# Score groups of all pairs in one software pipeline over five periods, all three counts on ScalarE, the residual added by matmul

## The diff under test

A group now passes through five periods, one for each group that is counted. Period (k, g) makes the scores of the group two ahead, takes the maxima and the first guess of the next, makes all three counts of its own on ScalarE, runs the last pass, exponentials, masks and the product with the values for the one before, and divides for the one two before. `smallest_kept` is cut in two at tile 7, with the first new guess between. Guess state has a copy for each group. The input bias enters the token matmul as a row, and projection bias and residual enter `project` as two more matmuls, for which GpSimd keeps a copy of the transposed input; GpSimd's three additions for them are gone. The flag for repairs is read by VectorE from PSUM.

```diff
+            def keep_h0t(k):
+
+                pool.wait_ge(h0t_ok, 2 * k + 2)
+                if positive(k):
+                    pool.wait_ge(att_ok, 2 * k)
+                pool.sem_inc(passed, 1)
+                pool.tensor_copy(h0oA[:], h0tA[:])
+                pool.tensor_copy(h0oB[:], h0tB[:]).then_inc(h0o_ok, 1)
...
+            def period(k, kk, g):
+                if g == 1:
+                    if pair_ok(kk + 1):
+                        ln2(k + 1)
+                    if pair_ok(kk):
+                        keep_h0t(k)
+                if g == 2 and pair_ok(kk - 1):
+                    lnA(k - 1)
+                if is_group(kk, g, 2):
+                    q_masked(*group_at(k, g, 2))
+                if g == 1:
+                    if pair_ok(kk + 2):
+                        ln1(k + 2)
+                    if pair_ok(kk - 2):
+                        scatter(k - 2)
...
-            def counts(g, v, tiles):
-
-                need(v)
-                for t in range(tiles):
...
-                                               ALU.add, accum_out=cur[0:R, 1, t:t + 1]))
...
+            def next_guess(k, g, nth):
+
+                dve.wait_ge(cnt_ok, 3 * (GROUPS * k + g) + nth)
+                need(tick(dve.tensor_scalar(cur[:, g, 1, :], bal[:, g, :], -0.5, TOK / 2, ALU.mult, ALU.add)))
...
                     need(tick(dve.tensor_tensor(new[:], new[:], sb_[:], ALU.mult)))
...
+            def smallest_kept(g, tiles, done):
+
+                first, last = tiles[0], tiles[-1]
+                for t in range(first, last + 3):
...
+            def period(k, kk, g):
+                if g == 0:
+                    kept[:] = 0, 0
+                if is_group(kk, g, -2):
+                    divided(*group_at(k, g, -2))
+                if is_group(kk, g, -1):
+                    done = {}
+                    smallest_kept(group_at(k, g, -1)[1], range(0, HALF_TILES), done)
+                if is_group(kk, g):
+                    next_guess(k, g, 1)
+                if is_group(kk, g, -1):
+                    kept[0] = threshold(smallest_kept(group_at(k, g, -1)[1], range(HALF_TILES, TILES), done))
+                if is_group(kk, g, 1):
+                    dve.wait_ge(s_evac, n_of(*group_at(k, g, 1), 0) + 1)
+                    dve.sem_inc(calm, 1)
+                    for j in range(SLOTS):
+                        kept[1] = maxima(*group_at(k, g, 1), j)
+                if is_group(kk, g):
+                    next_guess(k, g, 2)
+                if is_group(kk, g, 1):
+                    first_guess(group_at(k, g, 1)[1], kept[1])
+                if is_group(kk, g, -1):
+                    repair(*group_at(k, g, -1), kept[0])
+                    dve.wait_ge(e_ok, group_ok(*group_at(k, g, -1)))
+                    dve.sem_inc(passed, 1)
+                    masks(group_at(k, g, -1)[1])
+                if is_group(kk, g):
+                    next_guess(k, g, 3)
+                if g == 0:
+                    if pair_ok(kk - 2):
+                        gate_mix(k - 2)
+                    if pair_ok(kk + 1):
+                        dve.wait_ge(y_evac, 2 * (k + 1) + 2)
+                        dve.sem_inc(passed, 1)
+                        ln(h0, st2, mv2, ln2_stats)
+                if g == 1:
+                    if pair_ok(kk - 1):
+                        dve.wait_ge(att_ok, 2 * (k - 1) + 2)
+                        dve.sem_inc(passed, 1)
+                        ln(att, stA, mvA, lnA_stats)
+                    if pair_ok(kk - 2):
+                        place(k - 2, kk - 2)
+                    if pair_ok(kk + 2):
+                        ln1(k + 2)
+                if g == 2 and pair_ok(kk - 1):
                     gate_top(k - 1)
...
-            def signs_of(k, g, nth, t0):
-
-                act.wait_ge(guess_ok, 2 * (GROUPS * k + g) + nth)
+            def signs_of(k, g, nth):
+
+                act.wait_ge(guess_ok, 3 * (GROUPS * k + g) + nth)
                 v = []
-                for t in range(t0, TILES):
+                for t in range(TILES):
                     R = rows_of(t)
                     if len(v) > 1:
                         act.wait_ge(act_c, v[-2])
...
+            def period(k, kk, g):
+                if g == 0:
                     taken[0] = 0
+                if is_group(kk, g):
+                    signs_of(k, g, 1)
+                if g == 0 and pair_ok(kk - 2):
+                    act.wait_ge(dm_ok, k - 1)
+                    act.activation(e2[:], dm[:], ACT.Exp).then_inc(e2_ok, 1)
+                if g != 1:
+                    if is_group(kk, g, 1):
+                        values(group_at(k, g, 1)[1])
+                    if is_group(kk, g, 2):
+                        prep(*group_at(k, g, 2))
+                if is_group(kk, g, -1):
+                    exps(*group_at(k, g, -1))
+                if is_group(kk, g):
+                    signs_of(k, g, 2)
+                if g == 1:
+                    if pair_ok(kk - 1):
+                        attended(k - 1)
+                    if pair_ok(kk - 2):
+                        placed(k - 2)
+                    if is_group(kk, g, 1):
+                        values(group_at(k, g, 1)[1])
+                    if pair_ok(kk + 1):
+                        transposed(h0tA, h0tB, h0t_ok, (h0o_ok, k + 1) if pair_ok(kk) else None)
+                    if is_group(kk, g, 2):
+                        prep(*group_at(k, g, 2))
+                if g == 0 and pair_ok(kk + 1):
+                    tok1(k + 1, (1,))
+                if g == 2 and pair_ok(kk + 2):
+                    tok1(k + 2, (0,))
+                if is_group(kk, g):
+                    signs_of(k, g, 3)
+                if g == 2 and pair_ok(kk - 1):
                     transposed(h1tA, h1tB, h1t_ok)
                     bank = ma_take()
                     act.activation(lg[:], bank[0:BT, 0:NB * EX].rearrange("p (b e) -> p b e", e=EX),
                                    ACT.Copy).then_inc(lg_ok, 1)
+                for j in range(SLOTS):
+                    if is_group(kk, g, -1):
+                        pt_copy(*group_at(k, g, -1), j)
+                    if is_group(kk, g, 2):
+                        s_copy(*group_at(k, g, 2), j)
...
                     pe.wait_ge(ma_free, free.now())
                     for b in range(2):
+                        dst = bank[0:BT, b * EMB:(b + 1) * EMB]
+                        pe.matmul(dst, ones_row[:], cv_row[:], start=True, stop=False)
                         for c in range(NC):
-                            ins = pe.matmul(bank[0:BT, b * EMB:(b + 1) * EMB], xT[:, c, b * BT:(b + 1) * BT],
-                                            w_tok[:, CH * (c % 2) + c // 2, :], start=(c == 0), stop=(c == NC - 1))
-                    ma_done(ins, y_evac, 2 * k + i + 1)
+                            ins = pe.matmul(dst, xT[:, c, b * BT:(b + 1) * BT],
...
             def project(k):
                 pe.wait_ge(ot_ok, GROUPS * k + GROUPS)
+                pe.wait_ge(h0o_ok, k + 1)
                 for im in range(2):
                     bank = ma_wait()
                     for hf in range(2):
                         tok = slice(hf * BT, (hf + 1) * BT)
                         dst = bank[0:BT, hf * EMB:(hf + 1) * EMB]
                         half = slice(64 * im, 64 * im + 64)
+                        own = slice((2 * im + hf) * BT, (2 * im + hf + 1) * BT)
                         pe.matmul(dst, ot[:, im, tok], wpA[:], start=True, stop=False)
-                        ins = pe.matmul(dst, ot[half, 2, tok], wpC[half, :], start=False, stop=True)
-                    ma_done(ins, att_ok, 2 * k + im + 1)
+                        pe.matmul(dst, ot[half, 2, tok], wpC[half, :], start=False, stop=False)
+                        pe.matmul(dst, h0oA[:, own], residA[:], start=False, stop=False)
+                        ins = pe.matmul(dst, h0oB[:, own], residB[:], start=False, stop=True)
...
             def flag(k, g):
 
                 pe.wait_ge(miss_ok, GROUPS * k + g + 1)
+                pe.matmul(psX[0:1, 2 * TOK:2 * TOK + TILES + 1], ones_col[:], missed[:], start=True, stop=True).then_inc(flag_ok, 1)
...
+            def period(k, kk, g):
+                if g == 0:
                     used[0] = 0
+                if g == 1:
+                    if pair_ok(kk - 1):
                         project(k - 1)
+                    if pair_ok(kk - 2):
+                        rows(k - 2)
+                    if is_group(kk, g, -1):
+                        flag(*group_at(k, g, -1))
+                if is_group(kk, g, 1):
+                    values(*group_at(k, g, 1))
+                if g == 1 and pair_ok(kk + 1):
                     pe.wait_ge(h0_ok, k + 2)
                     transposes(h0, k + 1, h0t_ok)
+                if is_group(kk, g, 2):
+                    prep(*group_at(k, g, 2))
+                if g != 1 and is_group(kk, g, -1):
+                    flag(*group_at(k, g, -1))
```

(132 more changed lines are left out.)

355 lines of the change are left out of this document (96 added, 259 removed).

## What the kernel has to compute

```python
B, c, H, Wd = x.shape                                   # 64 images, 3 x 224 x 224
p = patches(x)                                          # 196 tokens of 16 * 16 * 3 = 768
y = layer_norm(p, ln1_w, ln1_b) @ W + b                 # to 192
h = layer_norm(y, ln2_w, ln2_b)
q, k, v = split(h @ W_qkv + b_qkv)                      # 12 heads of 16
s = einsum('bhqd,bhkd->bhqk', q, k) * 16 ** -0.5
kth = top_k(s, int(0.4 * 196))[0][..., -1:]             # the 78 largest of each row stay
a = softmax(where(s >= kth, s, min)) @ v
h = _layernorm(h + a @ W_proj + b_proj)
# mixture of experts: top 2 of 8 experts, gates by softmax of the two logits
h = _layernorm(h + sum_e gate_e * (relu(h @ W1[e] + b1[e]) @ W2[e] + b2[e]))
```

## The kernel as it stood

| what | value |
|---|---|
| time, median of 3 runs | 6255.43 us (6253.68 to 6266.69) |
| the profiled execution, its own time | 6255.95 us |
| its span in the trace | 6254.1 us |
| busy over the span: PE, DVE, ACT, POOL | 4016.9, 4417.4, 2638.7, 1460.8 us |
| DVE busy, 250 to 2310 us | 1865.74 us of 2060 |
| PE busy, 250 to 2310 us | 1337.87 us of 2060 |
| ACT busy, 250 to 2310 us | 1064.68 us of 2060 |
| granted TensorE clock, mean of the span | 0.732 |

### Its profile

How to read it: one execution, slowest core, us unless ns; L and a number is a source line. 1 busy time by engine, 2 the same in 40 slices (tenths; PEclk the granted TensorE clock), 3 DMA queues, 4 the chain that set the end, 5 groups by cost and what they waited for, 6 DMA issues and landing times.

```text
span 6254.1 us, 95531 instructions
## 1 busy us (share of the span) xinstructions
PE 4016.9 (64%) x23960; PEld 3307.0 (53%) x23960; DVE 4417.4 (71%) x20495; ACT 2638.7 (42%) x8255; POOL 1460.8 (23%) x1597
## 2 busy tenths in 40 slices
PE   4666666666665666666656666655548999999200
PEld 3455555555554555555545555544437888888200
DVE  4999989999998998999989998988871111111233
ACT  3554555555554455455545555544431222222111
POOL 2122222222222222222222222222220000000577
PEclk7767666776666666677767676766758999999655
DMA  2011111111111111111111111111002211111233
GB/s 26 11 22 15 18 14 14 16 14 14 20 16 14 15 17 14 14 16 14 14 14 19 16 16 16 14 14 14 6 11 68 60 54 53 54 55 54 74 95 89
DMA packets 733186, 173.99 MB, mean 28 GB/s; under 512 B 625564, under 2 KB 716022, under 8 KB 732896
## 3 DMA queue, kind: packets, MB, share of 16 engines
q1 hardware_dynamic: 707296, 131.24, 11.6%
q0 software_dynamic: 25600, 40.17, 2.4%
HBM read 110.34 MB, written 60.95 MB: 27 GB/s over the span
## 4 chain that ended last, share of the span: by engine, by line
DVE 43%; PE 31%; ACT 11%; issue 6%; POOL 5%; DMA 2%; SPq 1%; DVEq 1%; ACTq 0%; POOLq 0%; another core or an unknown queue 0%
ACT signs L1124 8%; PE psM L1426 6%; DVE junk L713 6%; DVE work L762 5%; DVE work L755 5%; DVE low L768 4%; PE psX L1359 4%; DVE top L680 3%; POOL yg L609 3%; PE psT L1342 3%; PE psS L1327 2%; PE psT L1416 2%; PE psT L1417 2%; DVE st L658 2%; PE psX L1417 2%
## 5 line engine op out<-in xcount | busy, mean ns | idle before, releaser
L1124 ACT ACTIVATE signs<-S,cur 121x196 bf16<-121x196 f32 (+1 forms) x1728 | 766.1, 444 | 862.5 <-DVEq L898 440.2
L1327 PE MATMUL psS<-qk,qm 128*121 128x197 f32 (+1 forms) x2496 | 670.0, 436 | 337.7 <-ACT S L1101 209.3
L1342 PE MATMUL psT<-ident,E 121*98 121x121 f32 (+1 forms) x2496 | 469.8, 344 | 557.8 <-ACT Pt L1135 340.6
L1327 PEld LDWEIGHTS psS<-qk,qm 128*121 128x121 f32 (+1 forms) x2496 | 584.7, 252 | 433.7 <-ACT S L1101 252.8
L713 DVE TENSOR_SCALAR_CACHE_REDUCE junk<-S,cur 121x196 bf16<-121x196 f32 (+1 forms) x2016 | 694.7, 412 | 11.4 <-DVE cur L744 11.4
L1342 PEld LDWEIGHTS psT<-ident,E 121*98 121x98 f32 (+1 forms) x2496 | 334.9, 162 | 686.1 <-issue 536.0
L762 DVE SCALAR_TENSOR_TENSOR work<-work,S 121x196 f32<-121x196 f32 (+1 forms) x1248 | 586.2, 470 | 0.0
L609 POOL DMA_INDIRECT yg<-moe_out,slot_c x256 | 255.2, 997 | 1228.6 <-DMA moe_out<-my 1140.4
L1426 PE MATMUL psM<-w,mh 128*128 128x192 f32 x2544 | 534.5, 332 | 1.5
L548 POOL TENSOR_TENSOR qm<-qk,hmask 128x1568 f32<-128x1568 f32 x96 | 269.1, 2803 | 1065.1 <-DVEq L895 532.0
L1101 ACT ACTIVATE S<-psS 121x394 f32<-121x394 f32 (+1 forms) x672 | 310.3, 473 | 442.2 <-PE psS L1327 439.1
(11 more groups left out here) (250 smaller groups left out, 8538.7 us busy)
## 6 DMA issues: line engine op xcount, KB each, us to landing
xt<-in_x_dram SPq DMA_DIRECT2D x384, 98.0 KB
xin<-moe_in SPq DMA_DIRECT2D x106, 192.0 KB, 2.4
moe_out<-my SPq DMA_DIRECT2D x106, 192.0 KB, 2.0
moe_res<-h SPq DMA_DIRECT2D x32, 294.0 KB
res<-moe_res SPq DMA_DIRECT2D x32, 294.0 KB
out_dram<-res SPq DMA_DIRECT2D x128, 73.5 KB
w<-in_L_ffn_W_dram SPq DMA_DIRECT2D x16, 576.0 KB
w1A<-in_L_ffn_W_dram SPq DMA_DIRECT2D x16, 384.0 KB
```

What stands on the lines that cost most here:

```text
L1124: act.activation(signs[0:R, t % 2, :], S[0:R, g, t, 0:TOK], ACT.Sign, bias=cur[0:R, 0, t:t + 1], scale=-1.0, accum_out=bal[0:R, t:t + 1]). ...
L1327: ins = pe.matmul(psS[jj % 2][0:R, i, :], qm[:].rearrange("p h n -> p (h n)")[:, t * TR:t * TR + R], qk[:, 1, :], start=True, stop=True)
L1342: ins = pe.transpose(psP[j % 2][0:BT, i, f, 0:R], E[0:R, t, f * BT:(f + 1) * BT], ident[0:R, 0:R])
```

## Forecast, written ahead of the run

The prediction took a 43 us loop through VectorE, ScalarE and TensorE to bound each period. Token stage and gate logits added, 144 us plus 40 for fill and drain gave 6440, lowered for overlap to 6350 us, 8 in 10 between 5900 and 6600.

## Measured

Run time went up by 2.0%.

The changed kernel takes 6382.94 us (6379.38 to 6388.14, 4 runs) against 6259.15 us before in the same comparison: a ratio of 1.0198, 95% interval 1.018 to 1.0215. It is slower by 124 us.

A forecast was written before the change was run, and what follows sets the result against it.

The forecast's parts named there:

- That busy time would not decide: Whole period: VectorE's 33 us or ScalarE's 34 would bound a group by busy time alone; the prediction did not expect that.
- a loop through three engines: Division, last pass, second new guess, third signs, copies, TensorE's product, next division: together 43 us a period.
- The size, 143.5 us a pair: Steady pair of three periods: about 143.5 us against 139, giving 32 x 4.5 = 144 us over the kernel.
- transposes and scores behind the third signs: TensorE's part of the loop: 4.9 + 6.8 us, two of seven steps able to run early, so 9 us.
- Fill and drain: Start and end of the deeper pipeline: together about 40 us longer.
- the expert part: The kernel's expert part: claimed unchanged by the change.
- the sum of 6440: Whole kernel: 6255 + 184 = 6440 us, before an allowance for overlapping pieces.
- The way to the other side: Interleaved steps: higher TensorE clock, 1.1 us a step, shorter token matmul, 42 us periods, about 5880 us; chance of faster 0.38.

## Afterwards

### Why the prediction was right in direction, and which of its steps failed

**The main cause.** The kernel became slower by 124 us mainly because the new order took ScalarE's count out of the wait for the token matmul. Before, a whole set of signs (5.86 us) stood between the copies ahead of that matmul and the copy behind it, and ScalarE waited 0.2 us for it. In the new order the third signs come behind the stage, and ScalarE waits 10.0 us for it twice a pair. With the third signs put back inside the stage, and nothing else changed, the kernel took 5956.0 us instead of 6382.9: 427 us less, more than three times the loss. The second part is the input bias: with it left out the kernel took 6188.2 us, and with it as a 98-row product 6223.7 us. Each of the three edits alone brings the kernel below the 6259.2 us of before. They were not run together.

**That busy time would not decide: right.** VectorE's busy time fell by 841 us, and the time rose. The Trainium skill, Perfetto Trace Analysis, section Identifying the Most-Contended Engine, names the engine with the highest occupancy as the one to optimise first. VectorE was that engine at 71% of the span, and the change brought it to 56%. As ordered the kernel lost 2% by it; with the third signs inside the token stage the same relief of VectorE came with a kernel 4.9% faster than before. So here that rule held only once the order of ScalarE's queue was right. The next section there, Optimization Strategy, asks to find the gaps on an engine and what ends them; by that reading the 279.4 us that ScalarE waited for the token matmul in 2,050 us of the changed kernel lead to the cause, and the run with the third signs moved agrees.

**That a loop through three engines would bound every period, by way of VectorE's second new guess and the third signs: this step failed.** The loop was to run from the division through last pass, maxima and second new guess to the third signs, and from there through copies and product to the next division; in two of three periods the token stage was to end 5 us behind that guess. The guess came about when it was put, 22.6 us into a period where 23.5 was the estimate, but it bounds no period. Two of three, those with a token stage, are bound by ScalarE's own queue: signs, exponentials, signs, token stage, signs, copies. In one of the two this holds from end to end, and the third signs start 9.8 us behind the guess. In the other the second signs wait 1.0 us for VectorE's first new guess, behind the division and half of the last pass, and the queue binds from there on. Had the guess bound these periods, the third signs could not have started earlier; put inside the stage they did, and both periods lost about 7 us. The third period is bound by a loop through VectorE, 41.8 us, but by way of the masks, not of the third signs: the chain that ended last shows it, and with the second count back on VectorE that period took 45.6 us and the kernel 6427.5 us.

Moving the division behind half of the last pass took 101 us off, and a pair 3.3 us, but this does not show the loop through VectorE: the period without a token stage became 3.3 us longer, and the gain lay in the two others, where the token matmul took 7.5 and 7.1 us in place of 9.8 and 10.0. What made it shorter there stays open.

**The size, 143.5 us a pair: met (143.3), partly by luck, by terms that made up for each other.** The token matmul was put at 7.14 us, as before, and took 10.0: the four instructions of the bias row were left out of the sum (1.84 us), and the rest ran at half clock throughout (8.2 us). Against that, transposes and scores behind the third signs were put at 9 us, with two of their seven steps done ahead. In one such period, with those two ahead, they took 7.0 us at a granted clock of 0.77, where the estimate went by durations from a stretch at 0.70. The three periods were put at 43, 48 and 52.5 us and measured 41.8, 49.1 and 52.4.

**Fill and drain, put at 40 us, and the expert part, put as unchanged.** The first division came 49.2 us later, and all that lies behind the last one, the expert part with it, became 18.0 us longer. Against that the steps between first and last division grew by 56.2 us in all, where 144 had been put. The loss lies in the steady middle: 72 steps grew by 89 us. The first 12 and the last 11 steps, where stages are missing, together became 33 us shorter. The sum was 184 us, the measured loss 124.

**The forecast of 6350 us** had been set below the sum of 6440 because pieces overlap; 6383 lies between the two.

**The way to the other side,** the case in which the kernel would have become faster, had a granted clock above its mean in the interleaved steps of transposes and scores, a shorter token matmul and 42 us a period. It came true in part: the last steps ran 1.1 us apart, as that way had it, and the period without a token stage took 41.8 us. The two others spent about 10 us in the token matmul, at half clock, and took 49.1 and 52.4.

**What stays open.** The residual and projection bias as two more matmuls were not tried alone. The gains of the signs inside the stage and of the 98-row bias may overlap, since both shorten the same wait.

### What to carry to other kernels

When work is moved between engines that issue in order, list for each wait of the receiving engine what stood in it before: putting one set of signs back into a 10 us wait was worth 427 us here. In a pipeline with several stage kinds, look up in the trace which chain bounds each kind of period, as here two of three were held by one queue and the third by another, and moving the third signs shortened the first two by about 7 us each and left the third as it was. When an edit gains what was expected, look whether it gained it where it was expected: moving the division did not. A flag or a check that waits for another engine is best not put in front of ready work: in the kernel with the second count back on VectorE, moving the flag behind the token stage's twelve transposes brought 129 us.

### What the runs showed of the hardware

The number of rows of a matmul went with the clock granted around it. With two one-row matmuls (each two instructions, 0.95 and 0.89 us) among 24 instructions of 128 rows, the stage ran at a granted clock of 0.50, the 1.2 GHz level, from end to end, 10.0 us; with the same number of matmuls of 98 rows it rose within the stage to 1.00, the 2.4 GHz level, and the stage took 6.7 us. Twelve instructions took 4.09 us at the one level and 1.97 us at the other. Between 1,000 and 4,000 us the medians of the stage, for the two kinds of period that have one, were 9.8 and 10.0 us with one row, and 6.6 and 6.6 with 98. Ahead of the stage TensorE did the same in both: it waited for the flag, paused by the medians 0.7 and 2.7 us (0.9 and 2.7 with 98 rows) and made twelve transposes. The Trainium skill, TensorE: Matmul & The Clock Gate, section What's actually happening, states these two levels and that activity releases the throttle; the two levels and the rise agree with this trace.

One-row matmuls do not always keep the clock low: with the same one-row bias and only VectorE's division moved, the medians were 7.5 and 7.1 us, and one such stage ran at 0.74 in the mean, its last 2.1 us at 1.00. Ahead of that stage TensorE had paused 5.1 us and made the same twelve transposes. What decides between the two outcomes stays open.
